# Three or two parts of the hop matrix in each turn of the two message passes, in place of four and none

**Profiler page.** How to read it: one execution, slowest core, us unless ns; L and a number is a source line. 1 busy time by engine, 2 the same in 40 slices (tenths; PEclk the granted TensorE clock), 3 DMA queues, 4 the chain that set the end, 5 groups by cost and what they waited for, 6 DMA issues and landing times.

```text
span 8890.7 us, 135028 instructions
## 1 busy us (share of the span) xinstructions
PE 5945.9 (67%) x42197; PEld 4316.1 (49%) x42197; DVE 4692.0 (53%) x10280; ACT 1527.9 (17%) x4329; POOL 4978.1 (56%) x5265
## 2 busy tenths in 40 slices
PE   1277777777777877333333357777776878788777
PEld 1266666666666466333333322222225555555555
DVE  3499999999999299222222220000005555555555
ACT  1111111111112211000000000000003333333333
POOL 0376666666664176777777731111104777777776
PEclk9555655555555555555555579999995665656666
DMA  5555555555554354111111169999992222222222
GB/s 105 97 99 97 94 95 97 93 96 96 94 96 89 129 100 91 26 26 26 26 26 26 26 257 426 401 426 399 426 414 67 83 81 82 81 81 82 82 82 69
DMA packets 803225, 1176.34 MB, mean 132 GB/s; under 512 B 623063, under 2 KB 656279, under 8 KB 775466
## 3 DMA queue, kind: packets, MB, share of 16 engines
q1 hardware_dynamic: 630458, 923.60, 32.8%
q0 software_dynamic: 172528, 250.20, 13.4%
HBM read 921.76 MB, written 258.23 MB: 133 GB/s over the span
## 4 chain that ended last, share of the span: by engine, by line
POOL 28%; issue 21%; DVE 20%; DMA 14%; PE 11%; DVEq 3%; SPq 1%; ACT 0%; POOLq 0%; ACTq 0%
POOL arena L478 28%; DMA arena<-B_d 11%; DVE ps L1199 6%; DVE arena L1200 5%; PE ps L898 5%; DVE arena L1202 4%; DVE pair L1175 3%; PE ps L800 2%; PE ps L843 2%; DVEq L1167 1%; PE ps L829 1%; DMA attr_s<-arena 1%; PE ps L793 1%; DVEq L1168 1%; DMA arena<-tab,idx 1%
## 5 line engine op out<-in xcount | busy, mean ns | idle before, releaser
L478 POOL DMA_INDIRECT arena<-tab,idx x4992 | 4730.1, 948 | 2252.4 <-issue 1606.7
L843 PE MATMUL ps<-arena 128*128 128x64 f32 x6656 | 1399.0, 398 | 1067.2 <-DMA arena<-tab,idx 1065.0
L829 PE MATMUL ps<-arena 128*64 128x98 f32 x15872 | 1457.3, 359 | 686.9 <-DVE arena L1202 686.1
L843 PEld LDWEIGHTS ps<-arena 128*128 128x128 f32 x6656 | 1337.6, 307 | 1137.8 <-issue 1065.1
L829 PEld LDWEIGHTS ps<-arena 128*64 128x64 f32 x15872 | 1180.8, 211 | 929.6 <-DVE arena L1202 801.1
L898 PE MATMUL ps<-arena,ev 128*64 128x512 f32 (+1 forms) x4836 | 1113.0, 606 | 365.4 <-DMA arena<-B_d 291.4
L1200 DVE TENSOR_TENSOR arena<-arena,ps 128x784 f32<-128x784 f32 x992 | 954.9, 963 | 0.0
L898 PEld LDWEIGHTS ps<-arena,ev 128*64 128x64 f32 x4836 | 383.2, 144 | 1094.9 <-issue 750.2
L1161 DVE TENSOR_TENSOR arena<-relT,ps 128x1024 f32<-128x1024 f32 x624 | 759.5, 1217 | 251.9 <-issue 245.0
L515 POOL DMA_INDIRECT ev<-emb_d,dvI x186 | 175.3, 943 | 1257.8 <-PE ps L898 1043.7
L1175 DVE TENSOR_TENSOR X<-X,ps 128x64 f32 x832 | 183.8, 221 | 1169.2 <-PE ps L843 1154.6
(11 more groups left out here) (211 smaller groups left out, 3909.9 us busy)
## 6 DMA issues: line engine op xcount, KB each, us to landing
arena<-B_d SPq DMA_DIRECT2D x186, 3136.0 KB, 17.2
B_d<-stg SPq DMA_DIRECT2D x248, 784.0 KB
arena<-tab,idx POOLq DMA_INDIRECT x4992
arena<-rel_d SPq DMA_DIRECT2D x208, 256.0 KB
tab<-arena SPq DMA_DIRECT2D x26, 1024.0 KB, 3.9
attr_s<-arena SPq DMA_DIRECT2D x13, 512.0 KB, 8.8
stg<-attr_s SPq DMA_DIRECT2D x208, 32.0 KB
rec_d<-arena SPq DMA_DIRECT2D x6, 832.0 KB, 24.6
```

The source lines that it names most:

```text
L478: pool.indirect_dma_start(gat[:, r, k * width:(k + 1) * width], None, table, bass.IndirectOffsetOnAxis(ap=idx[:, r, k:k + 1], axis=0)).the ...
L829: ins = pe.matmul(ps[3 + j % 2][a * KP:(a + 1) * KP, i2 * KC:(i2 + 1) * KC], Lw[:, j % 2, t, :], Rc[:, j % 2, t, :], start=True, stop=True)
L843: ins = pe.matmul(ps[6 + r % 2][:, k * D:(k + 1) * D], S[:, r % 2, k, :], gat[:, r, k * D:(k + 1) * D], start=True, stop=True)
```

**Old kernel.**

| | us |
|---|---|
| median of 3 runs | 8904.81 (8902.08 to 8905.78) |
| the profiled execution | 8892.44 |
| its span in the trace | 8890.7 |
| first to last turn's gathers of message pass 0 | 363.46 to 2805.28 |
| first to last turn's gathers of message pass 1 | 3055.90 to 5177.06 |

**Task.**

```python
def L1(feat, weight, src, dst, etypes):          # relation-typed messages
    m = 0
    for r in range(16):
        m = m + where(etypes == r, 1.0, 0.0)[:, None] * (feat[src] @ weight[r])
    return segment_sum(m, dst)

def L2(all_emb, edge_vals, edge_index, n_layers):   # three hops with one sparse matrix
    dst, src = edge_index
    emb = acc = all_emb
    for _ in range(n_layers):                        # n_layers = 3
        emb = segment_sum(edge_vals[:, None] * emb[src], dst)
        acc = acc + emb
    return acc / (n_layers + 1)

x = x + L0(relu(layernorm(x)), ...)     # message pass 0 of the kernel
x = x + L1(relu(layernorm(x)), ...)     # message pass 1
x = x + L2(relu(layernorm(x)), ...)     # the three hops
x = x + L3(relu(layernorm(x)), ...)     # the edge pass
```

**Patch.** The chunks are no longer tied to iterations. `PER_TURN = (3, 2)`: every turn of pass 0 does three parts, and every turn of pass 1 does two, until all chunks are built. So pass 0 builds 39 chunks (`BUILT0` = 52 x 4 x 3 / 16) in its 208 turns, and pass 1 builds 23 in the first 184 turns, which are 46 iterations; the last 24 turns build nothing.

Since a chunk now begins at different places of an iteration, `message_turns` hands each turn a list of parts (chunk, position, buffer), and the loop bodies are longer: eight iterations per passage in pass 0 (`BODY`; 32 turns, six chunks) and four in pass 1 (16 turns, two chunks), with the first passage, and what is left over, written out. The preparation of the next chunk comes in the turn that holds a certain position of the current one (`next_chunk`): position 2 for POOL's gather, 6 for DVE, 9 for PE and ACT. SP loops over chunks. The parts themselves, the gathers and the accumulation are as before.

```diff
     SUBS = P // G
+    PER_TURN = (3, 2)
+    BODY = (8, 4)
+    BUILT0 = ITER * R * PER_TURN[0] // SUBS
+    FIRST = (0, BUILT0)
+    CHUNKS = (BUILT0, NCH - BUILT0)
+    BUILD_ITERS = tuple(k * SUBS // (R * t) for k, t in zip(CHUNKS, PER_TURN))
...
         def message_turns(n, eng, body):
-            body(0, 0, True, True)
-            with eng.Fori(0, (ITER - 2) // 2 if n == 0 else (NB2 - 2) // 2) as ii:
-                body(ii * 2 + 1, 1, True, True)
-                body(ii * 2 + 2, 0, True, True)
...
-            body(NB2 - 1, 1, True, False)
-            with eng.Fori(NB2, ITER - 1) as i:
-                body(i, 0, False, False)
-            body(ITER - 1, 0, False, False)
+            size, turn = BODY[n], PER_TURN[n]
+            per_body = size * R * turn // SUBS
+            def parts(b, k):
+                at = [[(k * R + r) * turn + t for t in range(turn)] for r in range(R)]
+                return [[(b * per_body + (FIRST[n] + o // SUBS), o % SUBS, (FIRST[n] + o // SUBS) % 2) for o in row] for row in at]
+            def whole(b, count):
+                for k in range(count):
+                    body(b * size + k, parts(b, k))
+            whole(0, size)
+            with eng.Fori(1, BUILD_ITERS[n] // size) as b:
+                whole(b, size)
+            whole(BUILD_ITERS[n] // size, BUILD_ITERS[n] % size)
+            if BUILD_ITERS[n] < ITER:
+                none = [[] for r in range(R)]
+                with eng.Fori(BUILD_ITERS[n], ITER - 1) as i:
+                    body(i, none)
+                body(ITER - 1, none)
+        def next_chunk(row, pos):
+            for c, at, h in row:
+                if at == pos and not (isinstance(c, int) and c == NCH - 1):
+                    return c + 1, 1 - h
+            return None
...
-                        if ahead and r == 0:
-                            matrix_rows(i + (n * ITER + 1), 1 - h)
+                        ahead = next_chunk(parts[r], 2)
+                        if ahead:
+                            matrix_rows(*ahead)
...
-                        if build:
-                            for j in range(QS):
-                                matrix_part(c, r, j)
-                        if ahead and r == 2:
-                            record_columns(c + 1, 1 - hh)
+                        for c, pos, h in parts[r]:
+                            matrix_part(c, pos)
+                        ahead = next_chunk(parts[r], 9)
+                        if ahead:
+                            record_columns(*ahead)
...
-            pe.wait_ge(s_["bev"], ITER * SUBS)
+            pe.wait_ge(s_["bev"], BUILT0 * SUBS)
...
-                        if build:
-                            for j in range(QS):
-                                matrix_part(c, h, r, j)
-                        if ahead and r == 1:
-                            record_weights(c + 1, 1 - h)
+                        for c, pos, h in parts[r]:
+                            matrix_part(c, h, pos)
+                        ahead = next_chunk(parts[r], 6)
+                        if ahead:
+                            record_weights(*ahead)
                         accumulate(n, i, r, acc)
```

More of the change, by code:

```diff
@@ L56, in gnn_kernel @@
     ITER = NC * P // (G * R)
-    NB2 = NCH - ITER
-    assert ITER % 2 == 0 and 2 < NB2 < ITER and NB2 % 2 == 0 and NCH <= KP
     SUBS = P // G
+    PER_TURN = (3, 2)
[4 more added lines that the diff above has]
+    BUILD_ITERS = tuple(k * SUBS // (R * t) for k, t in zip(CHUNKS, PER_TURN))
+    assert all(i * R * t == k * SUBS and i <= ITER for i, k, t in zip(BUILD_ITERS, CHUNKS, PER_TURN)) and NCH <= KP
+    assert all(b * R * t % (2 * SUBS) == 0 for b, t in zip(BODY, PER_TURN)) and min(BUILD_ITERS) > max(BODY)
     QS = SUBS // R
@@ L385, in matrix_out, with quarters @@
             def matrix_out(n):
[L387 to L390, removed]
+                def quarters(c):
                     for r in range(R):
                         sp.wait_ge(s_["bev"], c * SUBS + (r + 1) * QS)
-                        if not isinstance(i, int):
+                        if not isinstance(c, int):
                             sp.sem_inc(s_["turns_begun"], 1)
@@ L398, in quarters @@
                                      stg[:, r % 2, :].rearrange("p (i x) -> p i x", x=KC)).then_inc(b_out[r % 2], 16)
[L400 to L405, removed]
+                with sp.Fori(FIRST[n], FIRST[n] + CHUNKS[n]) as c:
+                    quarters(c)
             matrix_out(0)
@@ L490, in gathers, with groups @@
             def gathers(n, table):
-                def groups(i, h, build, ahead):
+                def groups(i, parts):
                     for r in range(R):
                         rows_of_group(n, i, r, table, D)
-                        if ahead and r == 0:
-                            matrix_rows(i + (n * ITER + 1), 1 - h)
+                        ahead = next_chunk(parts[r], 2)
+                        if ahead:
+                            matrix_rows(*ahead)
                 message_turns(n, pool, groups)
@@ L633, in columns_of, with matrix_part @@
                 act.copy(cols[:, h, :], ps[1][:, 0:3 * P]).then_inc(s_["cols_ok"], 1)
-            def matrix_part(c, r, j):
-                act.wait_ge(s_["bmm"], c * SUBS + (r * QS + j + 1))
+            def matrix_part(c, pos):
+                act.wait_ge(s_["bmm"], c * SUBS + (pos + 1))
+                r, j = pos // QS, pos % QS
                 if j == 0:
@@ L647, in message_pass, with groups @@
                     act.copy(idx[:, r, :], table[:, r * G:(r + 1) * G]).then_inc(s_["idx_ok"], 1)
-                def groups(i, h, build, ahead):
-                    c = i + n * ITER
+                def groups(i, parts):
                     for r in range(R):
@@ L654, in groups @@
                             act.copy(idx[:, r, :], table[:, bass.ds((i * R + (R + r)) * G, G)]).then_inc(s_["idx_ok"], 1)
-                        if build:
-                            for j in range(QS):
-                                matrix_part(c, r, j)
-                        if ahead and r == 2:
-                            columns_of(c + 1, 1 - h)
+                        for c, pos, h in parts[r]:
+                            matrix_part(c, pos)
+                        ahead = next_chunk(parts[r], 9)
+                        if ahead:
+                            columns_of(*ahead)
                 message_turns(n, act, groups)
@@ L821, in record_columns, with matrix_part @@
                 ins.then_inc(s_["recT"], 1)
-            def matrix_part(c, r, j):
-                pe.wait_ge(s_["lhs_ok"], c * SUBS + (r * QS + j + 1))
-                wait(pe, s_["bev"], c * SUBS + (r * QS + j - 1))
+            def matrix_part(c, j):
+                pe.wait_ge(s_["lhs_ok"], c * SUBS + (j + 1))
+                wait(pe, s_["bev"], c * SUBS + (j - 1))
                 for t in range(G):
@@ L833, in segment, with groups @@
             def segment(n):
-                def groups(i, hh, build, ahead):
-                    c = i + n * ITER
+                def groups(i, parts):
                     for r in range(R):
@@ L1185, in record_weights, with matrix_part @@
                 dve.tensor_copy(tcol2[:, h:h + 1], tcolAll[:, bass.ds(c + 2, 1)]).then_inc(s_["tix_ok"], 1)
-            def matrix_part(c, h, r, j):
+            def matrix_part(c, h, j):
                 def column(f, w):
-                    s0 = f * P + (r * QS + j) * G
+                    s0 = f * P + j * G
                     return cols[:, h, s0:s0 + G].rearrange("p (k u) -> p k u", u=1).to_broadcast([P, G, w])
-                if r == 0 and j == 0:
+                if j == 0:
                     dve.wait_ge(s_["cols_ok"], c + 1)
-                u = c * SUBS + (r * QS + j)
+                u = c * SUBS + j
                 ohp = ps[2 + 3 * (j % 2)][:].rearrange("p (s k) -> p s k", s=G)
```

3 lines of the change are left out of this document (removed).

**Outcome.** Change in run time: -4.0%.

| | before | after |
|---|---|---|
| median of 4 runs, us | 8903.44 (8898.19 to 8905.78) | 8541.85 (8539.77 to 8543.92) |
| the profiled execution's span, us | 8890.7 | 8539.8 |

The ratio is 0.9595, with a 95% interval of 0.9578 to 0.9611: 361.6 us less, against 364.6 forecast from a median of 8904.81. The time lies inside the range and 2 us from the predicted 8540.

A forecast was written before the change was run, and what follows sets the result against it. DVE was taken to bound pass 0 and POOL the rest of pass 1; with three parts POOL would set pass 0. Savings of 317.2, 29.6 and 17.8 us, 364.6 in all, took the median from 8904.8 to 8540 us, range 8518 to 8590.

The forecast's parts named there:

- What bounds pass 0: Pass 0: DVE sets it before at 11.82 us a turn; with three parts POOL does, at 10.22 with preparations.
- The sum: Pass 0, first to last turn's first gather -317.2 us; its end -29.6; pass 1 -17.8; 364.6 us less in all.
- The preparation's price: POOL, both passes: preparing a chunk adds 1.25 us to the gathers' 9.986 us per turn.
- DVE's pace with three parts: Pass 0 after the change: DVE takes 9.36 us a turn, 0.86 us under POOL.
- the one for the loop: Pass 0: each loop passage of 32 turns adds one DVE turnaround of 2.92 us to DVE's count.
- The two agree, so DVE's count is complete: Pass 0 before: DVE's counted 11.82 us a turn matches the 11.75 us measured between POOL's turns.
- Rival 1: POOL's longer loop body stalls at each jump back, costing 12 us in pass 0 or 38 in both; chance 10%.
- Rival 2: Pass 0: DVE's parts wait for PE's group, a turn takes 11.5 us, 295 us of gain lost; chance 4%.
- Rival 3: Pass 0: PE's 17 instruction pieces per passage each stall it; slower from 4.7 us each; chance 3%, 2% for something between.
- A sign that I got wrong: Pass 0 after the change: PE's idle time would be mostly behind the gathers, no longer behind L1202.

The follow-up runs named there:

- the numbers swapped: Changed kernel with two parts per turn in pass 0 and three in pass 1, in place of three and two: 8520.4 us, ratio 0.9586 to the kernel before.

**Why the prediction was right, and where it was off.**

**What bounds pass 0.** Right, and shown from both sides: POOL's gathers are free before the change (one more costs 7 us, one less saves 1) and after it one more is paid in full (258.5 us). One less, after it, saves 152 us, down to the pace of DVE and PE.

**The sum.** -317.2, -29.6 and -17.8 us came out as -316.9, -28.8 and -17.8. It worked because the lower limit of pass 0 could be read in the same trace, in the part of pass 1 that builds nothing, where POOL already ran alone.

That the median came within 2 us of 8540 is luck. The forecast put the profiled execution at 8527.8 us and the median 12.4 above it, as before. The profiled execution took 8541.5, 13.7 more, and the median lay only 0.3 above it: two errors of that size cancelled. From span to span the gain is 350.9 us, and 350 on the one other chip that ran both kernels, so the 361.6 us of the medians may hold some 10 us that aren't the change's.

**The preparation's price.** 1.25 us for each of them held: POOL's turns are 9.99 us apart throughout, and 11.23 to 11.25 where a preparation stands.

**DVE's pace with three parts.** 9.36 us a turn was too low: 9.68 was measured. One step that failed is the one for the loop: it counted one turnaround of 2.92 us per passage, that of DVE. PE's turnaround, which did not exist as a cost before because its short body stayed in, takes 8.2 to 9.8 us with this body, and DVE stops twice. With one turnaround in place of four the same turns 80 to 200 went at 9.50, so this is 0.18 of the missing 0.32 us.

Most of the rest was missing before the change as well. "The two agree, so DVE's count is complete" compared 11.82 us with an average of 11.75 that holds the first two dozen turns at POOL's pace. Over turns 80 to 200 the kernel before goes at 11.94 us (first gathers at 1279.68 and 2712.87), 0.12 over the count, and the long bodies with four parts at 11.68 against a count of 11.55. DVE's short waits for PE and for its own results, 20.5 us between 600 and 2800 in the kernel before, are some 0.11 us a turn by my estimate (20.5 over 2200 / 11.94 turns); the count has no term for them. None of this reached the time, since 0.54 us a turn are still left and POOL runs ahead.

**Rival 1, POOL pays at its turnarounds.** It does not: no gap of 3 us shows, and pass 0 is 2116.2 us long, not 2128.

**Rival 2, no overlap.** Out: DVE and PE manage 9.68 us, not 11.5.

**Rival 3, PE starves.** Its premise came true. The instruction queue between 600 and 2480, where q8 brought nothing before:

```profile
q8 instruction: 110, 1.80, 0.5%
```

That is 19 pieces per loop passage, 17 by the estimate. But in straight code they cost nothing that shows, as rows 11 had said; only the jump back does: PE's idle time of "issue" in pass 0 is 38.1 us in four stops, all at the turnarounds, and 0.2 us elsewhere (the two lines below). At each stop pieces of q8 arrive, two at the one of 9.84 us. The rule of the Trainium skill ("Runtime: NRT & Kernel Launch", section "Instruction fetch mechanics") that a taken branch to code that isn't held costs a fetch agrees with the 9.84 us.

**A sign that I got wrong.** I expected PE's idle time in pass 0 to stand mostly behind the gathers. PE's groups there (parts, then products):

```profile
L845 PE MATMUL ps<-arena 128*64 128x98 f32 x9902 | 888.1, 356 | 360.9 <-DVE arena L1217 355.0 <-ACT stg L658 4.7 <-issue 0.2
L858 PE MATMUL ps<-arena 128*128 128x64 f32 x3312 | 666.3, 385 | 204.7 <-DMA arena<-tab,idx 151.7 <-issue 38.1 <-DVE pair L1190 11.6
```

355 us are still behind DVE and 152 behind the gathers. Within a turn PE waits for DVE's parts as before. After each turnaround DVE and PE are some ten us late, by the stops above; with 0.54 us a turn to spare they would take more than half of the passage to catch up, which is an estimate and not read from the trace. An engine's wait for its neighbour does not tell whether the neighbour sets the time. POOL's wait does here, because POOL is the only one that shows none.

**What to carry to other kernels.**

- Where work is built on the side of a loop, spread it so that each turn stays under the pace of the slowest engine that must run anyway, in every pass: read that pace from a stretch that has no side work, and count turns times pace. Below it, how the side work was divided no longer mattered here (the numbers swapped); above it, every turn paid.
- To tell which engine sets a stretch, add one instruction to it: where it bounds, the stretch grows by the full price times the turns (258 us here), and where it doesn't, the instruction disappears in its waits (7 us).
- Work spread unevenly over a loop needs a long body. Count what its jump back costs on each engine, and check that the slack of a passage covers it.

**What the runs showed of the hardware.**

- A loop's jump back stopped PE where its body was fetched anew, and the stop had two sizes: 9.2 to 9.8 us in the changed kernel's pass 0 (8.2 to 8.5 with seven gathers), with two pieces of q8 at the jump, and 2.3 to 2.9 us for the same body of 1042 float32 matmuls in pass 1 with the numbers swapped, with one piece. Between the jumps the pieces cost nothing that shows. With a body of 326 matmuls no piece was fetched between 600 and 2800, and PE showed no such stop.
- DVE's jump cost some 3 us in the short loop (2.92 in rows 7), and two stops of 3.07 and 3.25 us beside PE's long one.
- An indirect gather of 128 rows took POOL 943 to 948 ns of its own time and 0.3 us of issue, with 64 words per row as with 513, whatever DVE and PE did at the time.
